# Attention with a mixture of experts: value products for two key tiles at a time, maxima turned by two transposes, keys loaded in halves, ten exponential buffers

### Which function is being tuned?

```python
def attention(x, Wq, bq, Wk, bk, Wv, bv, Wp, bp, rel_h, rel_w):   # x: (4, 32, 32, 384), 12 heads of 32
    q, k, v = heads(x @ Wq + bq), heads(x @ Wk + bk), heads(x @ Wv + bv)
    attn = einsum('bqd,bkd->bqk', q, k) / sqrt(32)                # (48, 1024, 1024)
    attn = attn + rel_bias_h[..., None] + rel_bias_w[..., None, :]
    out = einsum('bqk,bkd->bqd', softmax(attn), v)
    return out @ Wp + bp

x = x + attention(ln(x, 1e-6), ...)
t = tokens(x)
t = t + shared_and_routed_experts(ln(t, 1e-5))                    # top 2 of 3 routed, one shared
```

### What does the change do?

The value products of key tiles 2g and 2g + 1 are issued together, eight matmul pairs in a row, two slots behind the second tile's last slot, instead of four at each key tile. The ring PT has ten buffers, not eight, and the exponential waits for the buffer ten slots back. For the maxima, VectorE's minimum of the two halves (nm_min) is gone: TensorE turns both halves with two transposes, and VectorE's reduction out of PSUM takes the place of the copy. The keys are loaded in two halves, each after its half was stored. rel_raw and nmT lie elsewhere in SBUF.

```diff
@@ -35,10 +35,10 @@
 IT = INNER // P
 EPS_C, EPS_T = 1e-6, 1e-5
 
-LAG = 2
+LAG, PAIRED = 2, 2
 ST_BANKS = 2
 MISC_BANKS = 3
-PT_BUFS = 8
+PT_BUFS = 10
 TILES = HG * QT
 QUADS = TT // 4
 SUMMED = 8
@@ -55,7 +55,7 @@
 G_AT = ((9, 12), (11, 13))
 GIN_AT = (20, 22)
 PROJ_AT = ((19, 23, 26, 30), (18, 23, 27, 31))
-K_AT, KIN_AT = (8, 16), 21
+K_AT, KIN_AT = (8, 16), (12.5, 20.5)
 V_AT, VT_AT = (17, 23), (21, 26)
 V_EARLY, VT_EARLY = (17, 22), (19, 27)
 X_AT, LN_AT = (8, 20), (11, 25)
@@ -108,7 +108,8 @@
     put(("gin", 0), sp=z + 17)
     both(("k", 0, 1), z + 16, 1, 1)
     put(("kout", 0, 1), sp=z + 16.5)
-    put(("kin", 0), sp=z + 16.7)
+    put(("kin", 0, 0), sp=z + 16.7)
+    put(("kin", 0, 1), sp=z + 16.8)
     for half in range(HALVES):
         put(("v", 0, half), pe=z + 17 + 2 * half)
         put(("lo", "v", 0, half), ve=z + 18 + 2 * half)
@@ -130,7 +131,6 @@
     put(("gout", 1), sp=z + 39)
     put(("gin", 1), sp=z + 42)
     for pair, n in enumerate((48, 71)):
-        put(("nmc", 0, pair), ve=z + n - 1)
         put(("nm", 0, pair), pe=z + n)
         put(("lo", "nm", 0, pair), ve=z + n)
         put(("nmdma", 0, pair), act=z + n + 1)
@@ -142,9 +142,10 @@
         for s in range(SLOTS):
             n = at + s
             put(("slot", n), pe=n, act=n)
-            done = n - LAG - (HG - 1)
-            if done >= 0 and done % HG == 0:
-                put(("pv", done // HG), pe=n)
+            group, left = divmod(n - LAG + 1, PAIRED * HG)
+            if group and left == 0:
+                for i in range(PAIRED):
+                    put(("pv", (group - 1) * PAIRED + i), pe=n)
             m, j = divmod(n, HG)
             if j == HG - 1 and 1 <= m % KT < SUMMED:
                 put(("sum", m), gp=n)
@@ -161,7 +162,6 @@
                 put(("hi", "bt", w, p), act=n + 1)
                 put(("lo", "bt", w, p), ve=n + 1)
             for pair, n in enumerate(NM_AT):
-                put(("nmc", w, pair), ve=at + n - 1)
                 put(("nm", w, pair), pe=at + n)
                 put(("lo", "nm", w, pair), ve=at + n)
                 put(("nmdma", w, pair), act=at + n + 1)
@@ -201,7 +201,7 @@
                 put(("hi", *s), act=n + 1)
                 put(("lo", *s), ve=n + 1)
                 put(("kout", gi + 1, half), sp=n + (1.5 if half == 0 else 2))
-            put(("kin", gi + 1), sp=at + KIN_AT)
+                put(("kin", gi + 1, half), sp=at + KIN_AT[half])
         if h == 1 and gi + 1 < NG:
             v_at, vt_at = (V_EARLY, VT_EARLY) if gi % GROUPS == 1 and gi + 2 < NG else (V_AT, VT_AT)
             for half in range(HALVES):
@@ -225,7 +225,8 @@
                 put(("lo", "T", tb, t), ve=n + 1)
     u = NU - 1
     end = NU * SLOTS
-    put(("pv", NU * KT - 1), pe=end + 1)
+    for i in range(PAIRED):
+        put(("pv", NU * KT - PAIRED + i), pe=end + 1)
     put(("take", u), act=end + 2)
     put(("den", u), pe=end + 2)
     for i in range(RECS):
@@ -310,14 +311,14 @@
         xn = lambda tb, t: x_second[:, t - 4, :] if tb and t >= 4 else xt[:, t % 4, :]
         on_hi = sb("on_hi", [P, HALF], F32R)
         on_lo = sb("on_lo", [P, HALF], F32R)
-        rel_raw = sb("rel_raw", [P, 2, REL + 1])
+        rel_raw = g_skewed[:, 0, 0:2, :, :].rearrange("p j a n -> p j (a n)")
         rel_g = sb("rel_g", [P, 2, 2, 2, REL + 1], F32R)
         ident = sb("ident", [P, P])
         ones = sb("ones", [P, D])
         biases = sb("biases", [P, 3, GROUPS])
         nm = sb("nm", [P, 2, TILES])
-        nm_min = sb("nm_min", [P, TILES])
-        nmT = sb("nmT", [TILES // 2, 2, P], F32R)
+        nmT = sb("nmT", [D + TILES // 2, P], F32R)
+        nm_row = lambda pair: nmT[pair * D:pair * D + TILES // 2, :]
         stats = sb("stats", [P, 4, 6])
         mv = sb("mv", [P, 4, 2])
         var = sb("var", [P, 4])
@@ -379,7 +380,6 @@
         dma_carry = sem("dma_carry")
         mx_full = sem("mx_full")
         mx_done = sem("mx_done")
-        nm_done = sem("nm_done")
         max_in = [sem(f"max_in{pair}") for pair in range(2)]
         s_full = sem("s_full")
         exp_done = sem("exp_done")
@@ -394,6 +394,11 @@
         SUMS = HG * (SUMMED - 1)
         done = lambda s: MISC[s] + 1
         freed = lambda s: FREE[s] + 1
+
+        def summed(n):
+
+            u, at = divmod(n, SLOTS)
+            return u * SUMS + max(at - HG, at % HG) + 1
 
         block = ctx.enter_context(nc.Block())
         WS = 4
@@ -451,23 +456,23 @@
                         sp.wait_ge(misc_free, freed(("k", gi, h)))
                         if gi >= 2:
                             sp.sem_inc(dma_carry, 1)
-                            sp.wait_ge(k_moved, (gi - 1) * 48)
+                            sp.wait_ge(k_moved, (gi - 1) * 96)
                         cols = slice(h * HALF, h * HALF + HALF)
                         sp.dma_start(k_rows[gi % 2].rearrange("(p a n) -> p a n", a=2, n=TOK)[:, :, cols],
                                      staging[:, :, 1, :].bitcast(F32)).then_inc(k_out[h], 16)
                     elif s[0] == "kin":
-                        gi = s[1]
-                        for h in range(HALVES):
-                            sp.wait_ge(k_out[h], (gi + 1) * 16)
+                        gi, half = s[1:]
+                        sp.wait_ge(k_out[half], (gi + 1) * 16)
+                        if gi >= 2:
                             sp.sem_inc(dma_carry, 1)
-                        if gi >= 2:
                             sp.wait_ge(s_full, (gi - 1) * HALVES * SLOTS)
                         else:
                             sp.wait_ge(k_blank, gi + 1)
-                        parts = k_rows[gi % 2].rearrange("(j d a n) -> a d j n", j=HG, a=2, n=TOK)
+                        cols = slice(half * HALF, half * HALF + HALF)
+                        parts = k_rows[gi % 2].rearrange("(j d a n) -> a d j n", j=HG, a=2, n=TOK)[:, :, :, cols]
                         for row in (0, 1):
-                            sp.dma_start(K[row:2 * D:2, gi % 2, :, A, :].bitcast(F32), parts[0]).then_inc(k_moved, 16)
-                        sp.dma_start(K[0:D, gi % 2, :, B, :].bitcast(F32), parts[1]).then_inc(k_moved, 16)
+                            sp.dma_start(K[row:2 * D:2, gi % 2, :, A, cols].bitcast(F32), parts[0]).then_inc(k_moved, 16)
+                        sp.dma_start(K[0:D, gi % 2, :, B, cols].bitcast(F32), parts[1]).then_inc(k_moved, 16)
                     elif s[0] == "qout":
                         u = s[1]
                         h = u % HALVES
@@ -654,24 +659,16 @@
                         last.then_inc(misc_hi, 1)
                 elif s[0] == "slot":
                     n = s[1]
-                    m, j = divmod(n, HG)
-                    u, kt = divmod(m, KT)
                     act.wait_ge(s_full, n + 1)
-                    if j == 0:
-                        if m >= 2:
-                            act.wait_ge(pv_done, m - 1)
-                        if u and kt == 1:
-                            act.wait_ge(misc_full, done(("den", u - 1)))
-                    if kt >= 2:
-                        act.wait_ge(sum_done, u * SUMS + HG * max(kt - 3, 0) + j + 1)
-                    elif u and kt == 0:
-                        act.wait_ge(sum_done, (u - 1) * SUMS + HG * (SUMMED - 2) + j + 1)
+                    if n >= PT_BUFS:
+                        act.wait_ge(pv_done, (n - PT_BUFS) // HG + 1)
+                        act.wait_ge(sum_done, summed(n - PT_BUFS))
                     nc.scalar.activation(PT[:, n % PT_BUFS, :], st_ps[n % ST_BANKS][:, :], ACT.Exp).then_inc(exp_done, 1)
                 elif s[0] == "nmdma":
                     u, pair = s[1:]
                     act.wait_ge(misc_free, freed(("nm", u, pair)))
                     to = Q[MAX_ROW:MAX_ROW + 1, u % HALVES, B, 2 * pair:2 * pair + 2]
-                    act.dma_start(to.rearrange("a j (t n) -> a (j t) n", n=P).bitcast(F32), nmT[:, pair, :].bitcast(F32)).then_inc(max_in[pair], 16)
+                    act.dma_start(to.rearrange("a j (t n) -> a (j t) n", n=P).bitcast(F32), nm_row(pair).bitcast(F32)).then_inc(max_in[pair], 16)
                 elif s[0] == "norm":
                     tb, t = s[1:]
                     act.wait_ge(ln_away, 2 * (LN["ln", tb, t // 4] - 1))
@@ -771,7 +768,8 @@
                             u, pair = item[1:]
                             if u:
                                 ve.wait_ge(max_in[pair], u * 16)
-                            nc.vector.tensor_copy(nmT[:, pair, :], ps[0:TILES // 2, 0:P]).then_inc(misc_free, 1)
+                            both = ps[0:TILES // 2, 0:2 * P].rearrange("p (a n) -> p n a", a=2)
+                            nc.vector.tensor_reduce(nm_row(pair), both, AX.X, ALU.min).then_inc(misc_free, 1)
                         elif item[0] == "proj":
                             u, t = item[1:]
                             if u and u % UNITS == 0 and t == 0:
@@ -782,13 +780,10 @@
                         u, i = s[1:]
                         n = MAX[s]
```

(17 more changed lines are left out.)

### What does the profiler show before the change?

How to read it: one execution, slowest core, us unless ns; L and a number is a source line. 1 busy time by engine, 2 the same in 40 slices (tenths; PEclk the granted TensorE clock), 3 DMA queues, 4 the chain that set the end, 5 groups by cost and what they waited for, 6 DMA issues and landing times. The chain is left out here.

```text
span 2408.1 us, 31235 instructions
## 1 busy us (share of the span) xinstructions
PE 2206.6 (92%) x11176; PEld 1623.0 (67%) x11176; DVE 1294.2 (54%) x2263; ACT 1001.7 (42%) x1617; POOL 1543.1 (64%) x1115
## 2 busy tenths in 40 slices
PE   4789899998999989999983899999899999999997
PEld 3456556565565655656541688888788888888886
DVE  5567767676777776777753454543233232333332
ACT  2255555554555555555541222223243333334341
POOL 4177677776778777788784431214876867676762
PEclk8699999999999999999996899999999999999999
DMA  6444542645426454264303222212454445454432
GB/s 217 96 103 106 131 112 75 160 105 128 106 75 168 107 125 112 77 169 112 77 7 140 64 58 53 53 40 100 138 138 138 121 136 138 130 146 127 142 86 27
DMA packets 249610, 261.53 MB, mean 109 GB/s; under 512 B 120688, under 2 KB 212592, under 8 KB 242160
## 3 DMA queue, kind: packets, MB, share of 16 engines
q1 hardware_dynamic: 223312, 167.16, 26.7%
q0 software_dynamic: 25376, 92.17, 13.5%
q10 hardware_dynamic: 768, 0.20, 0.0%
HBM read 169.43 MB, written 89.84 MB: 108 GB/s over the span
## 5 line engine op out<-in xcount | busy, mean ns | idle before, releaser
L598 POOL TENSOR_TENSOR psum_acc<-psum_acc,PT 128x512 f32<-128x512 f32 x576 | 731.2, 1301 | 60.6 <-ACT PT L669 58.7
L669 ACT ACTIVATE PT<-bank 128x512 f32<-128x512 f32 x768 | 453.4, 599 | 548.0 <-PE bank L928 531.3
L785 DVE TENSOR_REDUCE nm<-bank 128x1 f32<-128x512 f32 x768 | 518.9, 685 | 239.2 <-PE bank L906 235.2
L1475 DVE TENSOR_TENSOR bank<-bank,gated 128x512 f32<-128x512 f32 x156 | 109.1, 699 | 563.5 <-PE bank L1508 563.3
L1508 PE MATMUL bank<-hT_hi,ws_hi 128*128 128x512 f32 x936 | 369.5, 395 | 21.9 <-POOL ws_lo L1164 17.4
L1164 POOL TENSOR_TENSOR ws_lo<-raw,ws_hi 128x2304 fp32r<-128x2304 f32 x57 | 304.0, 5346 | 122.2 <-ACT ws_hi L1259 121.8
L906 PE MATMUL bank<-K,Q 128*128 128x512 f32 x768 | 335.7, 446 | 38.8 <-DMA Q<-q_rows 27.5
L1508 PE MATMUL bank<-hT_hi,ws_lo 128*128 128x512 f32 x936 | 370.2, 395 | 0.0
L1508 PE MATMUL bank<-hT_lo,ws_hi 128*128 128x512 f32 x936 | 369.8, 395 | 0.0
L927 PE MATMUL bank<-Q,K 128*128 128x512 f32 x768 | 319.7, 416 | 2.0 <-ACT PT L669 1.9
L906 PEld LDWEIGHTS bank<-K,Q 128*128 128x128 f32 x768 | 148.5, 194 | 235.1 <-DVE nm L785 157.3
(11 more groups left out here) (182 smaller groups left out, 3082.3 us busy)
## 6 DMA issues: line engine op xcount, KB each, us to landing
g_rows<-g_flat SPq DMA_DIRECT2D x192, 128.0 KB, 2.6
Q<-q_rows SPq DMA_DIRECT2D x72, 256.0 KB, 4.0
K<-k_rows SPq DMA_DIRECT2D x36, 512.0 KB, 7.8
k_rows<-staging SPq DMA_DIRECT2D x24, 512.0 KB, 3.2
q_rows<-staging SPq DMA_DIRECT2D x24, 512.0 KB, 3.1
g_skewed<-g_rows SPq DMA_DIRECT2D x192, 64.0 KB, 2.4
out<-ring SPq DMA_DIRECT2D x9, 768.0 KB, 3.5
w_hi<-w_split SPq DMA_DIRECT2D x33, 192.0 KB, 3.3
```

Source lines behind the costliest of these rows:

```text
L598: nc.gpsimd.tensor_tensor(psum_acc[:, j, :], slot(s[1] - 1) if kt == 1 else psum_acc[:, j, :], slot(s[1]), ALU.add).then_inc(sum_done, 1)
L669: nc.scalar.activation(PT[:, n % PT_BUFS, :], st_ps[n % ST_BANKS][:, :], ACT.Exp).then_inc(exp_done, 1)
L785: nc.vector.tensor_reduce(nm[:, i % 2, i // 2:i // 2 + 1], mx_ps[i % 2][:, :], AX.X, ALU.max, negate=True).then_inc(mx_done, 1)
L1475: nc.vector.tensor_tensor(u_ps[K % 2][:, :], u_ps[K % 2][:, :], gated[:, K % 2, :], ALU.mult).then_inc(hid_done, 1)
```

### What were the times without the change?

| | |
|---|---|
| time, median of 3 runs | 2413.08 us (2411.16 to 2415.14) |
| profiled execution: time, span | 2409.87 us, 2408.1 us |
| TensorE (PE) busy | 2206.6 us, 92% of the span |
| VectorE (DVE) busy | 1294.2 us, 54% |
| ScalarE (ACT) busy | 1001.7 us, 42% |
| GpSimd (POOL) busy | 1543.1 us, 64% |
| 500 to 700 us of the span, inside attention: PE, DVE, ACT, POOL busy | 185.2, 142.7, 106.3, 145.8 us of 200 |

### Did it help?

The edit saved 1.6% of the run time.

| | before | after |
|---|---|---|
| time, median | 2412.12 us (2405.75 to 2415.14) | 2372.71 us (2370.76 to 2374.08) |
| ratio to before, 95% interval | | 0.9839 (0.9818 to 0.9861) |
| span of the profiled execution | 2408.1 us | 2371.5 us |
| first to last score matmul of attention (starts, TensorE's timeline) | 102.36 to 1272.19 us | 99.82 to 1235.0 us |

The kernel is 1.6% faster, 39 us. Attention's slots take 1135.2 us where they took 1169.8: nearly all of the gain lies there, some 2.5 us ahead of it, nothing behind it.

What follows compares the result with a forecast made beforehand. The prediction took what TensorE spends or waits during attention to set the time. Pairs 4 us plus turned maxima 14 less 3 given back made 15 us less, 2398 us, 8 in 10 between 2377 and 2411.

Steps and rivals of the forecast that it cites:

- the split key loads: Key loads in two halves during attention: said, with the ten buffers, to lie off the path; no gain counted.
- the pairs: Value products in attention: merged groups save at most 28 us, most lost at the unit boundary; 4 us kept.
- the turned maxima: TensorE's wait for nm_min: 20 us off, less 6 us for second transposes, 14 us gained.
- less 3: VectorE's maxima in attention: longer stretches without value products crowd them; 3 us given back.
- second transposes: TensorE's turning of the maxima: 48 extra transposes at an estimated 0.12 us, 6 us in all.
- 0.29 us saved a merge: Value products on TensorE: price of entering and leaving the 32-column form, saved 96 times, 28 us at most.
- its way to the slower side: Between rarer groups TensorE outruns VectorE's maximum banks and the exponentials: 0.3 us in 96 stretches, 2421 us; slower 0.10.

### Why the time fell by 39 us, and where the prediction of 15 us went wrong

**The main cause is the start of the key load.** Before, the first maximum of every second unit stood waiting, 27.5 us in 11 waits. It needs the new keys as well as the new queries, and 1.5 MB of keys, asked for some 6 us ahead of the queries, were still moving. The queries landed last, 0.9 to 1.6 us behind the last key transfer; for 14.0 of the 27.5 us the keys themselves had not landed. The change sends half of the keys about eight slots earlier. With that one part alone the kernel took 2374.89 us (ratio 0.9853), against 2372.71 (0.9839) for the whole change; the wait fell to 0.6 us. With the keys in halves but both at the old slot it took 2414.06 (1.0032), so it is when the bytes start, not the size of a transfer. Whether the keys' own landing or the queries' delay behind them weighs more was not separated by a run; both end with the same load. Both loads are issued by SyncE. The Trainium skill, "DMA: Bandwidth & Descriptors", section "Queues, rings and completion order", says that SyncE owns one ring on each of the same 16 DMA engines and that descriptors there are consumed in ring order; the trace agrees in that a query load with the whole keys ahead of it took up to 8.6 us to land, and at most 5.2 with half of them ahead.

**The step that failed** is the prediction's sentence that the split key loads lie off the path, 0 us; alone they were worth 36 us. They lay on the path twice: they carried data that the waiting maximum needs, and they stood in front of the queries. The sign was there to read: 11 waits for 23 boundaries, each at the start of a unit behind a key load and none behind the others, and a wait for the keys (`k_moved`) in the code of that maximum. The prediction took the query load's time to land as given and asked only what work of TensorE hides it.

**That the direction came right was luck.** The prediction's gain came from the pairs (4 us) and the turned maxima (14), less 3. With these two and the keys loaded whole as before, the kernel took 2429.33 us (ratio 1.0075): slower, by 18 us. It is the part put at nothing that made the whole faster.

**A second thing was missed: a long wait costs more than its length.** The earlier key load alone gave 36 us where the waits held 27.5, and putting the keys whole back into the changed kernel cost 57 us for 31 us of waits. Behind waits of 3.55 and 5.15 us TensorE's matmuls start 0.43 us apart instead of 0.23, at the lower clock (granted 0.50 from 555 to 560 us of the kernel before). The mean granted clock over 100 to 1200 us is 0.987 before, 0.971 with the pairs and turned maxima but whole keys, 0.996 in the changed kernel, and 0.996 with the earlier key load alone. From 0.987 to 0.996 is about 10 us of 1100, the size of the 9 us that the waits leave open; from 0.971 to 0.996 is 28 us, the size of the 26 that they leave open of the 57.

**The turned maxima: mechanism right, size depends on the rest.** The prediction put 20 us of removed waits less 6 for second transposes, 14. The transpose's waits for VectorE fell from 25.2 to 2.7 us. Alone the step gave 10 us (0.9952), since the query wait took some back (34.7 us against 27.5). Beside the earlier key load it gave 0.0075 of the time, 18 us (0.9853 to 0.9778). A pair of the transposes costs little: two of them stand in 0.22 us (723.80 to 724.02), about 0.1 more than one (750.64 to 750.76 before).

**The pairs of value products: the saving was sized right, and the give-back was mis-sized and looked for in the wrong place.** The prediction had 0.29 us saved a merge and 28 us in all; the trace shows 0.33. It then kept 4 us of gain, as it expected the slots without value products before the boundary to lengthen the query wait. In fact pairing loses: alone the kernel was slower by 1.08%, 26 us, and beside the two other parts pairing takes the ratio from 0.9778 to 0.9839, about 15 us (22 between the two profiled executions, 2349.6 and 2371.5, which ran on chips some 7 us apart). In the run with the pairs alone, part of the loss is the clock, 0.97 granted over 100 to 1200 us against 0.99. Slot by slot, the changed kernel against the same one with single groups, in units without a key load before them:

| interval behind slot | single groups | pairs | |
|---|---|---|---|
| 5, 13, 21, 29 | 2.58, 1.55, 1.89, 1.64 us | 1.36, 0.46, 0.69, 0.54 us | group taken away |
| 1, 9, 17, 25 | 1.96, 2.87, 1.88, 1.89 | 2.82, 3.74, 2.74, 2.75 | group doubled |
| 31 | 0.82 | 1.86 | waits for the exponentials |
| 14 | 1.50 | 2.16 | waits for ScalarE's evacuation (g_flat) |
| 22 | 1.28 | 1.66 | waits for the row maxima |
| 6 | 2.31 | 2.66 | waits for VectorE's g_flat |

The first two lines sum to 1.16 us saved (4.61 less 3.45), 28 us in 24 units, as forecast. The last four lose 2.43, 1.04 of it at slot 31; other intervals give 0.20 back, and the net is 1.07 us a unit lost. With nothing between the scores of slots 29 to 31 but a few short matmuls, TensorE outruns ScalarE, which also has 1.2 us of bias evacuation there. TensorE then stands at slot 0 of the next unit for an exponential, 14.8 us in all in the changed kernel and 1.6 with single groups. A group of value products was not only a cost: it was the work that covered the other engines' latency. The prediction named this as its way to the slower side, at 0.3 us for each of 96 stretches; it is real and larger. Attention's slots take 1135.2 us with pairs and 1111.0 with single groups, 24 lost; with the 28 saved, some 52 us were given back. The waits that the trace lists for TensorE's matmuls in attention grow by 39 of them (26 to 65 us); the other 13 are in no wait that it lists, and stay open.

TensorE's restart on going into the 32-column form and out agrees with the Trainium skill, "TensorEngine Tiling (Array Packing)", section "Key Properties", that changing the tiling mode drains the engine: 0.33 us a merge here.

In sum: key load early about 36 us gained, turned maxima 10 to 18, pairing 15 to 26 us lost, 39 measured. The forecast gain was less than half of it. One of the three parts works against the other two: without the pairs the kernel took 2350.84 us.

### What carries over to other kernels?

Where a wait for a transfer appears only at every second boundary, ask what else is moving at that moment and what else the waiting instruction needs: the trace names only the load that landed last. Start the long transfer ahead of it earlier. Merging work to save restarts on the busiest engine also removes the filler that covers the other engines; compare start to start, slot by slot, before counting the saving. Measure the parts of a compound change apart: here one of three was a loss of over half a per cent that the sum concealed.

### What did the runs show of the hardware?

Idle stretches of TensorE of 3.55 us (changed kernel with the keys loaded whole) and 5.15 us (kernel before) were followed by several microseconds at the lower of its two clocks (matmul starts 0.43 us apart behind the wait that ended at 252.83, back to 0.23 by 257.51; a granted clock of 0.50 from 555 to 560 us). Loading the keys whole in the changed kernel added 31 us of waits and cost 57. A wait of 1.25 us (before, to 756.66) left the clock at 1.00.

In the kernel before, a load of 256 KB that SyncE issued 5.7 to 6.7 us after it had begun to issue 1.5 MB landed 0.9 to 1.6 us behind the last of these, 4.7 to 8.6 us after its own issue; with no such load ahead it took 3.2 to 3.5 us.
